# Attention on one core: value products in two blocks of three key tile pairs instead of three blocks of two

### What does this kernel compute?

```python
# x: (16, 100, 128), ctx_1024: (16, 1444, 128); HEADS = 16, HEAD_DIM = 8
q = (query @ Wq.T + bq).reshape(N, Lq, HEADS, HEAD_DIM)
k = (key @ Wk.T + bk).reshape(N, Lk, HEADS, HEAD_DIM)
v = (value @ Wv.T + bv).reshape(N, Lk, HEADS, HEAD_DIM)
energy = jnp.einsum('nqhd,nkhd->nhqk', q, k) * scale
score = jax.nn.softmax(energy, axis=-1)
out = jnp.einsum('nhqk,nkhd->nqhd', score, v).reshape(N, Lq, E)
return out @ Wo.T + bo
```

### Which lines change?

Per step, the value products run in two blocks of three pairs (the held pairs 3, 4, 5 of the step before, then 0, 1, 2) instead of three blocks of two, and the ring of exponentials has six places instead of four. The order of the row maxima, the K and V parts and the shift's transpose on TensorE is written out anew, and VectorE takes the low part of a K chunk at other places among its maxima (`LOW_AT`).

```diff
-    AV_GROUPS = {1: (4, 5), 3: (0, 1), 5: (2, 3)}
-    AV_HELD = AV_GROUPS[1]
-    RING = 4
+    AV_HELD, AV_FIRST = (3, 4, 5), (0, 1, 2)
+    RING = 6
...
         QUERY_PAIR, SHIFT_PAIR, TURN_PAIR = 0, 4, 5
+        LOW_AT = {1: 2, 5: 4, 9: 10}
...
-                if j == SHIFT_PAIR and is_step(s + 1):
-                    shift(s + 1)
...
-                for j in range(0, PAIRS, 2):
-                    score_pair(par, g, s, b, j, ahead)
-                    row_max(2 * j)
-                    for k in range(2 * j, 2 * j + 4):
-                        extra(k)
-                    score_pair(par, g, s, b, j + 1, ahead)
-                    row_max(2 * j + 1)
-                    row_max(2 * j + 2)
-                    attend_pairs(*(ahead(-1) if j == 0 else (par, g, s, b)), AV_GROUPS[j + 1])
-                    row_max(2 * j + 3)
+                score_pair(par, g, s, b, 0, ahead)
+                row_max(0)
+                score_pair(par, g, s, b, 1, ahead)
+                row_max(1)
+                extra(1)
+                row_max(2)
+                attend_pairs(*ahead(-1), AV_HELD)
+                row_max(3)
+                score_pair(par, g, s, b, 2, ahead)
+                extra(5)
+                row_max(4)
+                row_max(5)
+                score_pair(par, g, s, b, 3, ahead)
+                row_max(6)
+                score_pair(par, g, s, b, 4, ahead)
+                row_max(7)
+                row_max(8)
+                if is_step(s + 1):
+                    shift(s + 1)
+                attend_pairs(par, g, s, b, AV_FIRST)
+                row_max(9)
+                extra(9)
+                score_pair(par, g, s, b, 5, ahead)
+                row_max(10)
+                row_max(11)
...
-                    if k in K_SLOTS.get(g, {}):
-                        chunk = K_SLOTS[g][k]
+                    for slot in [i for i in K_SLOTS.get(g, {}) if LOW_AT[i] == k]:
+                        chunk = K_SLOTS[g][slot]
```

### Where does the old version spend its time?

How to read it: one execution, slowest core, us unless ns; L and a number is a source line. 1 busy time by engine, 2 the same in 40 slices (tenths; PEclk the granted TensorE clock), 3 DMA queues, 4 the chain that set the end, 5 groups by cost and what they waited for, 6 DMA issues and landing times. The chain is left out here.

```text
span 2858.8 us, 63587 instructions
## 1 busy us (share of the span) xinstructions
PE 2541.8 (89%) x19829; PEld 1776.2 (62%) x19829; DVE 2122.1 (74%) x4396; ACT 1661.7 (58%) x3297; POOL 682.7 (24%) x847
## 2 busy tenths in 40 slices
PE   5965799999999846999999999795999999999798
PEld 3652466666666524666666666593666666666698
DVE  4458687888788786787887878684888788888666
ACT  2421466666666522666666666422666666666687
POOL 2000222323222202232223222252323232222000
PEclk9978799999999976999999999796999999999899
DMA  5610332332332102323323332102332332231100
GB/s 154 205 53 0 81 77 54 83 72 54 81 72 54 48 0 44 74 55 81 72 63 71 72 75 60 38 0 45 84 73 54 80 72 63 71 72 32 68 1 12
DMA packets 69763, 180.42 MB, mean 63 GB/s; under 512 B 14316, under 2 KB 41312, under 8 KB 69184
## 3 DMA queue, kind: packets, MB, share of 16 engines
q1 hardware_dynamic: 69668, 179.23, 25.4%
HBM read 71.34 MB, written 0.82 MB: 25 GB/s over the span
## 5 line engine op out<-in xcount | busy, mean ns | idle before, releaser
L897 DVE TENSOR_REDUCE attn_mx<-attn_pmax 100x1 f32<-100x484 f32 (+1 forms) x2304 | 1445.5, 655 | 293.1 <-PE attn_pmax L737 266.9
L1017 ACT ACTIVATE attn_pbuf<-attn_sc 128x800 f32<-128x800 f32 x1152 | 962.6, 839 | 349.5 <-PE attn_sc L762 331.7
L737 PE MATMUL attn_pmax<-attn_T,attn_R 96*100 96x484 f32 (+1 forms) x2304 | 905.4, 428 | 56.8 <-DVE attn_mx L897 49.2
L762 PE MATMUL attn_sc<-attn_R,attn_T 100*128 100x400 f32 (+1 forms) x2304 | 672.4, 374 | 0.3
L737 PEld LDWEIGHTS attn_pmax<-attn_T,attn_R 96*100 96x100 f32 x2304 | 369.4, 167 | 410.6 <-DVE attn_mx L897 345.9
L782 PE MATMUL attn_acc<-attn_pbuf,all_vaug 128*32 128x200 f32 x9288 | 517.2, 340 | 26.1 <-issue 24.6
L782 PEld LDWEIGHTS attn_acc<-attn_pbuf,all_vaug 128*32 128x32 f32 x9288 | 241.7, 109 | 252.7 <-issue 197.2
L762 PEld LDWEIGHTS attn_sc<-attn_R,attn_T 100*128 100x128 f32 (+1 forms) x2304 | 361.9, 185 | 19.9 <-issue 10.7
L1084 POOL TENSOR_TENSOR attn_R<-attn_ms,all_mask 4x400 fp32r<-4x400 f32 x192 | 163.7, 853 | 543.4 <-ACT attn_ms L1008 543.4
L1076 POOL TENSOR_TENSOR attn_hl<-attn_qb,attn_hl 32x100 fp32r<-32x100 f32 x192 | 76.4, 398 | 777.5 <-ACT attn_hl L1002 777.5
L1008 ACT ACTIVATE attn_ms<-attn_sc 4x100 f32<-4x100 f32 x192 | 47.4, 247 | 349.9 <-PE attn_sc L762 294.3
(11 more groups left out here) (335 smaller groups left out, 3120.3 us busy)
## 6 DMA issues: line engine op xcount, KB each, us to landing
attn_T<-attn_khi SPq DMA_DIRECT2D x384, 180.5 KB, 3.8
all_cT<-in_ctxT SPq DMA_DIRECT2D x64, 722.0 KB, 4.2
attn_T<-attn_klo SPq DMA_DIRECT2D x192, 180.5 KB, 3.9
bidaf_cN<-in_ctx SPq DMA_DIRECT2D x16, 704.0 KB
ffn_w<-in_L_fc1T SPq DMA_DIRECT2D x1, 2048.0 KB, 7.7
ffn_w<-in_L_fc2T SPq DMA_DIRECT2D x1, 2048.0 KB, 13.9
ffn_bias<-in_L_bias SPq DMA_DIRECT2D x1, 1024.0 KB
all_X<-in_x SPq DMA_DIRECT2D x1, 800.0 KB
```

Source lines behind the costliest of these rows:

```text
L737: nc.tensor.matmul(pmax[0:S, k % 2, 0:MC[c]], R[0:KROWS, g, h, :], T[0:KROWS, par, g, at:at + MC[c]], start=True, stop=True).then_inc(max_ ...
L762: mm = nc.tensor.matmul(sc[0:n, 2 * (j % 2) + i, 0:GQ], T[0:SROWS, par, g, t * P:t * P + n], R[0:SROWS, g, :, :].rearrange("p h s -> p (h ...
L897: dve.tensor_reduce(mx[:, sp, h, c:c + 1], pmax[0:S, k % 2, 0:MC[c]], AX.X, ALU.max)\
L1017: act.activation(pbuf[:, place(g, j), :, :], sc[:, 2 * (j % 2):2 * (j % 2) + 2, 0:GQ], ACT.Exp)\
```

### What were the times without the change?

| | |
|---|---|
| median of 3 runs | 2860.4 us |
| profiled execution | 2860.61 us, span 2858.8 us |
| mean granted TensorE clock | 0.944 of full speed; 1.00 from 1250 to 1650 us |
| TensorE busy | 2541.8 us (89%) |
| VectorE busy | 2122.1 us (74%), of it 1445.5 us in 2304 row maxima (L897) |
| ScalarE busy | 1661.7 us (58%), of it 962.6 us in 1152 exponentials (L1017) |
| GpSimd busy | 682.7 us (24%) |
| value products (L782) | 9288 records, mean 340 ns |

### Did it help?

Run time went up by 4.2%.

The changed kernel takes 2980.53 us (median of 4 runs, 2978.41 to 2984.09) against 2860.72 us (median of 4 runs): a ratio of 1.0419, 95% interval 1.0401 to 1.0437. It is slower by 119.8 us. The granted TensorE clock, 0.944 in the mean, is the same in both.

A forecast was written before the change was run, and what follows sets the result against it. TensorE was taken to set the attention step's length, VectorE close behind. From 2860.72 us, 52 us saved by one block less per step, less 12 us given back, led to 2820 us, range 2782 to 2860.

The forecast's parts named there:

- a saving of 52 us for the removed switch: Three attention layers, TensorE's chain: one block of value products less per step saves 0.27 us in 192 steps, 52 us.
- a give-back of only 12 us for the new places of the blocks: Attention steps: the longer block and six maxima between blocks cost 0.06 us a step, 12 us of the saving.
- a switch's price of some 0.27 us: Attention steps, TensorE: switching into and out of one block of value products takes about 0.27 us.
- the 8.4 us that it gave to VectorE's twelve maxima: Attention step of 10.5 us: VectorE's twelve row maxima take 8.4 us of busy time, close behind TensorE.
- The strongest rival: Attention steps: VectorE becomes the pacer, each step gains 0.1 us of waiting over the saving, 2880 us; chance of slower 0.15.
- the larger ring: Exponentials in attention: the ring of six causes no wait, as every block follows a score product awaiting the same exponentials.
- the shift's later transpose: Attention steps: the later shift causes no wait, as every block follows a score product awaiting the same exponentials.
- The 0.655 us per reduction: VectorE in attention: each of the two maxima that the two PSUM banks let it have queued takes 0.655 us.
- the some 1.2 us of the longer block: TensorE in attention: the longer block of value products lasts about 1.2 us, against 0.89 us for a two-pair block.

### Why was the prediction wrong?

**Main cause.** The second block of value products stands two row maxima too late. With that block alone moved from behind the row maximum 8 to behind 6 (they count from 0 to 11 in a step), and everything else of the change kept, the kernel took 2890.3 us instead of 2980.5: 90 of the 120 us lost. Between the maxima 4 and 6 VectorE normalises, reduces a maximum and negates; the two PSUM banks stay full meanwhile, and TensorE needs work that asks for no bank. The kernel before had a block there. The late place costs most in the two of every four steps in which the change also has VectorE take the low part of a K chunk, 0.59 us, right ahead of the normalising. There TensorE waits 0.65 and 0.32 us ahead of two maximum products and then runs a block of 1.22 us, behind which VectorE is idle for 0.99 us. Moving the block shortened such a step by 0.76 us and each of the other two, which hold V parts, by 0.15.

**The steps that failed: a saving of 52 us for the removed switch, and a give-back of only 12 us for the new places of the blocks.** The prediction took TensorE, busy 97% of the stretch, as the engine that sets the step, with VectorE, at 80%, close behind, and so counted the whole switch as saved. They bind each other: with VectorE's maxima halved and TensorE's products untouched, the kernel before fell by 112 us (one run). No run shows the 52 us. Two long blocks with the second in the early place took 2890.3 us, three short blocks in the otherwise same new order 2885.2 us, intervals overlapping, where 52 us in favour of the long ones had been forecast. The two also differ in where the blocks stand, and the run with both long blocks cut in two and the parts moved forward (2975.6 us against 2980.5) changes place and switches at once. So a switch's price of some 0.27 us of TensorE's time is neither shown nor refuted; what is shown is that one block less did not make the step shorter.

**The give-back was mis-sized, and this turned the sign.** The prediction took off 0.06 us a step for a block that outlasts the maxima that two banks hold; the place of the second block alone cost 90 us, 0.47 a step. Its comparison does not hold in its own figures, as a block of 1.2 us is shorter than two reductions of 0.655 us, and the 8.4 us that it gave to VectorE's twelve maxima are all of VectorE's work: the maxima are 7.9 of it. VectorE's idle time grew from (400 - 320.6)/38 = 2.09 to (400 - 306.4)/36 = 2.60 us a step, 0.51 more, and the step grew by 0.55. A row that could have warned is VectorE's wait of some 0.75 us ahead of its reciprocal in each step, with a block starting right behind it: the block runs while VectorE normalises. The prediction read one block and one switch and not what VectorE did during it.

**The strongest rival had the right sign and part of the mechanism, at a sixth of the size.** It had VectorE become the pacer because six maxima stand between blocks and the K chunks' low parts stall it, for 2880 us. Against the kernel before, that is 20 us where 120 were measured. The low parts are where the late block costs most. But VectorE did not become the pacer, as its idle time grew, and the even spacing of six is not the fault: with four and eight maxima between the blocks, the second one moved forward, the kernel was 90 us faster. The new places with the three short blocks kept took 2885.2 us, 23 us above the kernel before; moving K and V parts away from behind the long blocks, and one low part behind its next maximum, gained 36 us (2944.6).

**What held.** That neither the larger ring nor the shift's later transpose makes a long wait of its own is borne out as far as it goes: moving one block gave back 90 us with the ring of six and the shift left as the change has them. The 0.655 us per reduction and the some 1.2 us of the longer block, measured as 1.22, were as the prediction had them.

**Open.** With halved maxima the kernels before and after still differ by 61 us (2749.1 and 2810.1, one run each), so the speed of the reductions explains only half of the loss. By their traces the rest sits in the steps with a low part, 0.52 us each against 0.08 in the others; the moved block was not tried with halved maxima, and the low part was not moved alone. In the steps with V parts, 0.47 us of their loss of 0.62 stay when the block is moved forward, and 0.56 stay with three short blocks in the new order. Which of the new places costs that is not shown.

### What carries over to other kernels?

When two engines pass each other small buffers in a fixed order, work that needs none of the buffers is the filler that keeps them both going: before merging such work into larger pieces, look up in the timeline what the other engine does during each piece, and keep one where that engine has extra work. A removed switch is worth its time only if the engine then finds something to do; busy shares of 97% and 80% don't say which engine sets the time. The Trainium skill, Perfetto Trace Analysis, Optimization Strategy, has the same gap repeating on the engine that should be saturated as a sign that buffers for the next tile may be lacking; the trace of the kernel after fits, with idle times of 0.99 and 1.00 us ahead of TensorE's weights for the maximum 7 in two successive steps, while both banks wait for VectorE. No run tried a third bank.

### What did the runs show of the hardware?

The cost of a change between the two forms of product was seen from both sides: the weight port stands idle some 0.32 us behind a block of 32-column products and 0.2 to 0.4 us ahead of it, whether the block has one pair, two or three, while a third pair adds 0.33 us (1.22 against 0.89). The Trainium skill, TensorEngine Tiling (Array Packing), Key Properties, says that changing the tiling mode drains TensorE; these 0.32 us, for which the profile of the kernel after shows no other reason, fit that.

A row maximum over half the columns isn't half as long. The reductions of the halved kernel after, by tile:

```profile
L910 DVE TENSOR_REDUCE attn_mx<-attn_pmax x349: 395/409/412, 1300.9 to 1599.5; 100x1 f32<-100x242 f32 x117, 100x1 f32<-100x238 f32 x58
```

The median is 409 ns for about 242 columns against a mean of 655 ns for about 484: (655 - 409)/242 = 1.02 ns a column, and, by these two points, some 160 ns that don't depend on the columns. The Trainium skill, Vector Engine (DVE) Microarchitecture Reference, Measured stream behaviour on trn2, has 1.0417 ns a column; the runs agree within some 2%.
